# Four fused transformer blocks: q, k and v made three phases ahead, k gathered over two phases, v copied from SBUF to SBUF

### What does this kernel compute?

```python
for layer in (L0_SELF, L0_CROSS, L1_CROSS, L2_SELF, L2_CROSS, L3_SELF, L3_CROSS):
    h = norm(x)                            # L2 normalises after the residual instead
    q, k, v = h @ Wq, src @ Wk, src @ Wv   # src: h, or the context in a CROSS layer; L1 rotates q, k
    s = einsum('bqhd,bkhd->bhqk', q, k) / sqrt(8)      # causal or padding masks in L0_SELF and L2
    x = x + einsum('bhqk,bkhd->bqhd', softmax(s), v) @ Wo + bo
    if layer in (L0_CROSS, L2_CROSS, L3_CROSS):
        x = x + gelu(norm(x) @ W1 + b1) @ W2 + b2      # L2: no norm ahead, one behind
```

### Which lines change?

q, k and v of unit j+3 are made in phase j; turns and norms move ahead as well (TURN_IN 3 to 4, STATS 4 to 6). The store of k goes out in one phase, its gathering read in the next. v no longer goes through DRAM: ScalarE's copy, now a second one, writes it beside its ones and zeros in SBUF, and four transfers move it from there, with the ones and zeros, into a tile of eight buffers in which the 32 weight columns of a head are contiguous. VectorE does both subtractions of the maximum right behind it. Two waits are added to the phases outside the loop.

```diff
-QKV, TURN_IN, STATS = 2, 3, 4
+QKV, TURN_IN, STATS = 3, 4, 6
...
-        v_ones = sb("v_ones", [P, RING, 2, 32, HEADS // 2])
+        v_rows = sb("v_rows", [P, FAR, 2, HEADS // 2, V_COLUMNS])      # FAR = 8, V_COLUMNS = 32
+        v_ones = sb("v_ones", [P, FAR, 2, HEADS // 2, V_COLUMNS])
...
-                        sp.dma_start(rows[:, KV_HOME::SLOTS, :], qkv_rows[:, c, 1:3, :]).then_inc(kv_written[c].sem, 16)
-                    sp.wait_ge(kv_written[c].sem, kv_written[c].at(r, j))
-                    sp.dma_start(k_slots[:, c, :, :], k_windows(c)).then_inc(k_landed[c].sem, 16)
-                    for e in range(2):
-                        sp.dma_start(v_ones[64 * e:64 * e + 64, c, :, HD * e:HD * e + HD, :],
-                                     v_home[:, :, 64 * e:64 * e + 64]).then_inc(v_landed[c].sem, 16)
+                def rows_out(r, j):
+                    c, f = j % RING, j % FAR
+                    ...
+                    sp.dma_start(k_rows(c)[:, K_HOME:], qk_rows[:, c, 1, :]).then_inc(k_written[c].sem, 16)
+                    ...
+                    for e in range(2):
+                        for b in range(2):
+                            sp.dma_start(v_ones[64 * e:64 * e + 64, f, b, :, :], v_rows[64 * b:64 * b + 64, f, e, :, :]) \
+                                .then_inc(v_landed[f].sem, 16)
+                def spread(r, j):
+                    c = j % RING
+                    sp.wait_ge(k_written[c].sem, k_written[c].at(r, j))
+                    sp.dma_start(k_slots[:, c, :, :], k_windows(c)).then_inc(k_landed[c].sem, 16)
...
                 def phase(r, j, this, following):
-                        spread(r, j + QKV)
+                    if exists(r, j + QKV - 1):
+                        spread(r, j + QKV - 1)
+                    if exists(r, j + QKV):
+                        rows_out(r, j + QKV)
...
-                    nc.scalar.copy(qkv_rows[:, j % RING, :, :], ps_wide[:, 0:3 * P]
-                                   .rearrange("p (n t) -> p n t", t=P)).then_inc(rows_ready.sem, 1)
+                    nc.scalar.copy(qk_rows[:, j % RING, :, :], ps_wide[:, 0:2 * P].rearrange("p (n t) -> p n t", t=P)) \
+                        .then_inc(rows_ready.sem, 1)
+                    nc.scalar.copy(v_pairs(j % FAR), ps_wide[:, V_COLS].rearrange("p (e h d) -> p e h d", e=2, d=HD)) \
+                        .then_inc(rows_ready.sem, 1)
...
-                                                       v_ones[:, c, b, :, 4 * u + h],
+                                                       v_ones[:, f, b, 4 * u + h, :],
...
                         maxima(r, j)
                         shift(r, j, 0)
+                        shift(r, j, 1)
                     if has_mlp(r, j - DOWN):
                         mlp_residual(r, j - DOWN)
                     if exists(r, j - OUT):
                         residual(r, j - OUT)
                     if rope:
                         rope_products(r, j + QKV)
-                    if exists(r, j):
-                        shift(r, j, 1)
```

More of the change, by code:

```diff
@@ L51 @@
 RING = 4
+FAR = 8
+V_COLUMNS = 4 * HD
 LAG = 1
-QKV, TURN_IN, STATS = 2, 3, 4
+QKV, TURN_IN, STATS = 3, 4, 6
 VALUES, TURN_OUT, OUT = 2, 3, 4
@@ L73 @@
 N_BIAS = 20
-KV_ROW, KV_HOME = 2 * SLOTS * P, SLOTS - 1
+K_ROW, K_HOME = SLOTS * P, (SLOTS - 1) * P
 Q_COLS, K_COLS, V_COLS = slice(0, P), slice(P, 2 * P), slice(2 * P, 3 * P)
@@ L238, in build @@
         ctx_t = sb("ctx_t", [P, STREAMS, P])
-        qkv_rows = sb("qkv_rows", [P, RING, 3, P])
+        qk_rows = sb("qk_rows", [P, RING, 2, P])
+        v_rows = sb("v_rows", [P, FAR, 2, HEADS // 2, V_COLUMNS])
         k_slots = sb("k_slots", [P, RING, SLOTS, P])
-        v_ones = sb("v_ones", [P, RING, 2, 32, HEADS // 2])
-        zeros = sb("zeros", [P, KV_ROW])
-        kv_dram = nc.dram_tensor("kv_dram", (RING, (P + 1) * KV_ROW), F32).ap()
+        v_ones = sb("v_ones", [P, FAR, 2, HEADS // 2, V_COLUMNS])
+        zeros = sb("zeros", [P, K_ROW])
+        k_dram = nc.dram_tensor("k_dram", (RING, (P + 1) * K_ROW), F32).ap()
         row_max = sb("row_max", [P, HEADS])
@@ L313, in build @@
         rope_ready = signal("rope_ready", {L1_CROSS: 1})
-        twice = {n: 32 if n == L1_CROSS else 16 for n in range(LAYERS)}
-        kv_written = [signal(f"kv_written{c}", twice, RING) for c in range(RING)]
+        k_written = [signal(f"k_written{c}", 16, RING) for c in range(RING)]
         k_landed = [signal(f"k_landed{c}", 16, RING) for c in range(RING)]
-        v_landed = [signal(f"v_landed{c}", 32, RING) for c in range(RING)]
+        v_landed = [signal(f"v_landed{c}", 64, FAR) for c in range(FAR)]
         zeroed = sem("zeroed")
@@ L324, in build @@
         gelu_ready = signal("gelu_ready", with_mlp)
-        rows_ready = signal("rows_ready", {n: 1 for n in range(LAYERS) if n != L1_CROSS})
+        rows_ready = signal("rows_ready", {n: 2 for n in range(LAYERS) if n != L1_CROSS})
         rope_v_ready = signal("rope_v_ready", {L1_CROSS: 1})
@@ L344, in k_windows, with k_rows, v_pairs @@
         def k_windows(c):
[L347 to L353, removed]
+            rows = k_dram[c, K_HOME:K_HOME + P * K_ROW]
+            return bass.AP(tensor=rows.tensor, offset=rows.offset,
+                           ap=[[SLOTS * K_ROW, P // SLOTS], [K_ROW - P, SLOTS], [1, SLOTS * P]])
+        def k_rows(c):
+            return k_dram[c, 0:P * K_ROW].rearrange("(p x) -> p x", x=K_ROW)
+        def v_pairs(f):
+            wide = v_rows[:, f, :, :, :]
+            step = wide.ap[1][0] + HD
+            return bass.AP(tensor=wide.tensor, offset=wide.offset, ap=[wide.ap[0], [step, 2], wide.ap[2], [1, HD]])
         x_dram = a["x"].rearrange("(r n two) t c -> r n (two t) c", two=2, n=STREAMS)
@@ L488, in by_parity @@
         def by_parity(cols):
-            return cols.rearrange("p (e d h) -> p h e d", e=2, d=HD)
+            return cols.rearrange("p (e h d) -> p h e d", e=2, d=HD)
         def by_pair(cols):
@@ L514, in _ @@
                 load_constants(sp, 0)
+                def rows_out(r, j):
+                    c, f = j % RING, j % FAR
+                    rope = layer_of(j) == L1_CROSS
+                    if rope:
+                        sp.wait_ge(rope_ready.sem, rope_ready.at(r, j))
+                    else:
+                        sp.wait_ge(rows_ready.sem, rows_ready.at(r, j, 1))
+                    sp.dma_start(k_rows(c)[:, K_HOME:], qk_rows[:, c, 1, :]).then_inc(k_written[c].sem, 16)
+                    if rope:
+                        sp.wait_ge(rope_v_ready.sem, rope_v_ready.at(r, j))
+                    else:
+                        sp.wait_ge(rows_ready.sem, rows_ready.at(r, j))
+                    for e in range(2):
+                        for b in range(2):
+                            sp.dma_start(v_ones[64 * e:64 * e + 64, f, b, :, :], v_rows[64 * b:64 * b + 64, f, e, :, :]) \
+                                .then_inc(v_landed[f].sem, 16)
                 def spread(r, j):
                     c = j % RING
[L520 to L527, removed]
-                        sp.dma_start(rows[:, KV_HOME::SLOTS, :], qkv_rows[:, c, 1:3, :]).then_inc(kv_written[c].sem, 16)
-                    sp.wait_ge(kv_written[c].sem, kv_written[c].at(r, j))
+                    sp.wait_ge(k_written[c].sem, k_written[c].at(r, j))
                     sp.dma_start(k_slots[:, c, :, :], k_windows(c)).then_inc(k_landed[c].sem, 16)
-                    v_home = rows[:, KV_HOME + SLOTS, :].rearrange("(b k) x -> k b x", b=2)
-                    for e in range(2):
-                        sp.dma_start(v_ones[64 * e:64 * e + 64, c, :, HD * e:HD * e + HD, :],
-                                     v_home[:, :, 64 * e:64 * e + 64]).then_inc(v_landed[c].sem, 16)
                 def load_next(r, j, n):
@@ L552, in _ @@
                 for c in range(RING):
-                    sp.dma_start(kv_rows(c).rearrange("p n x -> p (n x)"), zeros[:, :]).then_inc(rows_cleared, 16)
+                    sp.dma_start(k_rows(c), zeros[:, :]).then_inc(rows_cleared, 16)
                 for s in [*range(0, STREAMS, 2), *range(1, STREAMS, 2)]:
@@ L621, in pre_norm_end @@
                     if layer in PRE_NORM:
+                        if isinstance(r, int):
+                            pool.wait_ge(turns_ready.sem, turns_ready.at(r, j - RING - TURN_IN))
                         inverse_root(r, j, pre_norm)
@@ L706, in copy_rows @@
                     act.wait_ge(qkv_ready.sem, qkv_ready.at(r, j))
-                    nc.scalar.copy(qkv_rows[:, j % RING, :, :], ps_wide[:, 0:3 * P]
-                                   .rearrange("p (n t) -> p n t", t=P)).then_inc(rows_ready.sem, 1)
+                    nc.scalar.copy(qk_rows[:, j % RING, :, :], ps_wide[:, 0:2 * P].rearrange("p (n t) -> p n t", t=P)) \
+                        .then_inc(rows_ready.sem, 1)
+                    nc.scalar.copy(v_pairs(j % FAR), ps_wide[:, V_COLS].rearrange("p (e h d) -> p e h d", e=2, d=HD)) \
```

(27 more changed lines are left out.)

### What did one profiled run look like?

The page is one execution under the profiler, slowest core; times in us unless marked ns, Lnnn a source line. Parts: engine busy times, 40 slices in busy tenths (PEclk is TensorE's granted clock), DMA queues, the critical chain, the costliest instruction groups (busy, mean ns, idle before and its releaser), DMA issues.

```text
span 2564.4 us, 98727 instructions
## 1 busy us (share of the span) xinstructions
PE 2276.3 (89%) x37613; PEld 1919.4 (75%) x37613; DVE 1852.0 (72%) x4653; ACT 1657.8 (65%) x2884; POOL 1390.3 (54%) x3557
## 2 busy tenths in 40 slices
PE   2689888999998897999999988899999989799987
PEld 2478776788887776778887777778888877678875
DVE  3368776777777777778776777677777777677863
ACT  0256654778776664677776765477777766467775
POOL 3244334877554433688654443487755543377843
PEclk6799999999999999999999999999999999999999
DMA  6133333333333333333333333333333322333321
GB/s 153 44 91 97 89 89 93 86 94 94 99 98 89 90 88 89 91 91 92 99 98 83 101 90 90 93 86 94 91 100 97 90 79 83 87 90 89 93 76 44
DMA packets 354629, 231.55 MB, mean 90 GB/s; under 512 B 151456, under 2 KB 295584, under 8 KB 354144
## 3 DMA queue, kind: packets, MB, share of 16 engines
q1 hardware_dynamic: 349152, 222.07, 30.4%
q10 hardware_dynamic: 4128, 1.65, 0.3%
q0 software_dynamic: 864, 1.28, 0.3%
HBM read 159.87 MB, written 65.01 MB: 88 GB/s over the span
## 4 chain that ended last, share of the span: by engine, by line
PE 34%; POOL 25%; issue 21%; DMA 13%; DVE 3%; SPq 2%; POOLq 1%; ACT 1%; DVEq 0%; ACTq 0%
DMA kv_dram<-qkv_rows 6%; PE ps_scores_t L825 6%; DMA k_slots<-kv_dram 6%; PE ps_out L813 5%; PE ps_scores L788 5%; PE ps_turn L873 3%; POOL x_bias L660 3%; PE ps_wide L895 3%; POOL pre_rstd L604 2%; POOL post_rstd L604 2%; PE ps_turn L878 2%; POOL post_normed L641 2%; POOL x L644 2%; PE ps_wide L853 2%; PE ps_wide L854 2%
## 5 line engine op out<-in xcount | busy, mean ns | idle before, releaser
L1118 DVE TENSOR_REDUCE row_max<-ps_scores 128x16 f32<-128x1024 f32 x448 | 548.6, 1224 | 444.1 <-PE ps_scores L788 259.4
L727 ACT ACTIVATE probs<-ps_scores_t 128x512 f32<-128x512 f32 x896 | 535.4, 598 | 168.0 <-PE ps_scores_t L825 165.8
L1124 DVE TENSOR_TENSOR shifted<-ps_scores,row_max 128x512 f32<-128x512 f32 x896 | 611.8, 683 | 16.0 <-issue 0.6
L825 PE MATMUL ps_scores_t<-ident,shifted 128*128 128x128 f32 x3584 | 572.9, 283 | 15.9 <-ACT probs L727 15.1
L788 PE MATMUL ps_scores<-k_slots,qkv_rows 32*64 32x256 f32 x7168 | 317.4, 409 | 200.4 <-DMA k_slots<-kv_dram 150.5
L717 ACT COPY pv_sb<-ps_out 128x256 f32<-128x256 f32 x448 | 167.1, 373 | 461.0 <-PE ps_out L813 458.0
L825 PEld LDWEIGHTS ps_scores_t<-ident,shifted 128*128 128x128 f32 x3584 | 398.5, 143 | 55.4 <-issue 21.6
L813 PEld LDWEIGHTS ps_out<-probs,v_ones 128*32 128x32 f32 x14336 | 278.6, 151 | 146.9 <-issue 146.9
L813 PE MATMUL ps_out<-probs,v_ones 128*32 128x64 f32 x14336 | 343.1, 237 | 4.8 <-issue 3.7
L788 PEld LDWEIGHTS ps_scores<-k_slots,qkv_rows 32*64 32x64 f32 x7168 | 108.9, 132 | 291.7 <-issue 195.6
L707 ACT COPY qkv_rows<-ps_wide 128x384 f32<-128x384 f32 x384 | 184.3, 480 | 132.8 <-PE ps_wide L863 129.2
(11 more groups left out here) (170 smaller groups left out, 4530.9 us busy)
## 6 DMA issues: line engine op xcount, KB each, us to landing
k_slots<-kv_dram SPq DMA_DIRECT2D x448, 256.0 KB, 3.0
kv_dram<-qkv_rows SPq DMA_DIRECT2D x384, 128.0 KB, 2.2
v_ones<-kv_dram SPq DMA_DIRECT2D x896, 32.0 KB, 2.6
kv_dram<-qkv_rows SPq DMA_DIRECT2D x128, 64.0 KB, 1.7
x_in<-in_x SPq DMA_DIRECT2D x64, 64.0 KB, 1.9
ctx_in<-in_ctx SPq DMA_DIRECT2D x64, 64.0 KB, 1.9
out<-x SPq DMA_DIRECT2D x64, 64.0 KB, 1.7
kv_dram<-zeros SPq DMA_DIRECT2D x4, 512.0 KB, 7.1
```

The costliest lines, as they stand in the source:

```text
L727: nc.scalar.activation(probs[:, u, :, :], ps_scores_t[:, :] .rearrange("p (h t) -> p h t", h=4), ACT.Exp, scale=SCALE).then_inc(probs_read ...
L825: ins = nc.tensor.transpose(ps_scores_t[:, h * P:(h + 1) * P], shifted[:, j % 2, u, h * P:(h + 1) * P], ident[:, :])
L1118: v.tensor_reduce(row_max[:, :].rearrange("p (g n) -> p g n", n=SLOTS), ps_scores[:, :, 0:256].rearrange("p g (n k) -> p g n k", k=LEN), A ...
L1124: v.tensor_tensor(shifted[:, j % 2, u, :].rearrange("p (g n k) -> p g n k", n=SLOTS, k=LEN), ps_scores[:, 2 * u:2 * u + 2, 0:256].rearrang ...
```

### How long did it take before?

| | before |
|---|---|
| median of three runs | 2578.21 us |
| profiled execution, its own time and its span | 2566.47 us, 2564.4 us |
| TensorE matmul, weight load busy | 2276.3, 1919.4 us |
| VectorE, ScalarE, GpSimd busy | 1852.0, 1657.8, 1390.3 us |
| values matmuls L813, their weight loads | 343.1, 278.6 us |
| k_slots read, time from issue to landing | 3.0 us |
| k and v store, time from issue to landing | 2.2 us |
| v_ones read, time from issue to landing | 2.6 us |
| DMA queue's wait for the store, ahead of the read (L530) | 784.9 us in 448 waits |
| granted TensorE clock | 0.967 of full speed |

### What was predicted before the run?

The prediction took TensorE to bound the kernel where the change acts. Its terms, 100 + 15 + 10 + 20 - 10 - 5 = 130 us off 2578, gave 2448 us, range 2375 to 2515.

### Did it help?

Change in run time: -8.4%.

The kernel after takes 2359.36 us (median of four runs, 2358.46 to 2360.91), beside 2574.41 us before: 215 us or 8.4% less, ratio 0.9165 with a 95% interval of 0.9145 to 0.9186. The gain was forecast, but as 130 us; the time lies 16 us under the range.

A forecast was written before the change was run, and what follows sets the result against it.

The forecast's parts named there:

- the price of the lead: q, k, v made a phase earlier: 100 us for k, 10 for normalised inputs, less 5 for filling.
- the wait for k: TensorE's wait for k before the scores: nearly all of 150.5 us goes as a wait, 100 us counted as gain.
- the inputs: TensorE's wait for normalised inputs: normalising further ahead removes it, counted as 10 us of gain.
- a longer filling: At the start, the deeper pipeline adds a filling phase, counted as 5 us of cost.
- not all comes back: Where k waits are worst, VectorE is busy 45.1 of 64 us, so perhaps two thirds of TensorE's idle time closes.
- wait for shifted scores: Both shifts right behind the maximum free the score banks earlier: 15 of TensorE's 29.7 us of waiting gained.
- values matmuls: On TensorE, contiguous weights may shorten the 343 us of value matmuls, counted as 20 us of gain.
- ScalarE's second copy: One ScalarE copy becomes two, 61 us more over 384 times, mostly slack; charged as 10 us of cost.
- The rival that I priced at 2630 us: Split copy delays ScalarE, 61 us land on TensorE, four v transfers make k late: 2630 us; slower had 0.07.

### Why was the prediction right in direction and too small?

**The main cause: the third phase of lead.** With q, k, v (and the turns and norms ahead of them) made earlier in the kernel before, so that q, k, v are three phases ahead, and nothing else of the change, the time went from 2574.14 to 2398.66 us, 175.5 of the 215 us. With the lead taken from the kernel after, and the DMA queue kept from waiting for the store, 2358.87 us became 2746.54 us. k passes through two transfers between its copy and its use: the store took a median of 2.2 us from issue to landing and the gathering read 3.0 us, in a phase of 5.7 us. With two phases, TensorE waited 150.5 us for k; with the lead alone 38.9 us, and 10.9 us with the whole change. The prediction named this mechanism rightly. How much the earlier turns and norms carry of it wasn't tried; TensorE's waits for normalised inputs were 21.9 us in all before.

The Trainium skill, in "DMA: Bandwidth & Descriptors", section "Anatomy of one DMA", puts a fixed cost of about 2 us on a transfer (it describes one issued by GpSimd), most of it until the last byte is confirmed; the 1.7 us that this case's 64 KB stores, issued by SyncE, took in all is somewhat under it.

**The step that failed: the price of the lead.** The sum gave the earlier making of q, k, v 100 us for the wait for k and 10 for the inputs, less 5 for a longer filling: 105 us. It was worth 175.5 us by itself: TensorE's idle time fell by 122 us (2564.4 - 2276.3 to 2397.2 - 2231.1), and its busy time by 45 us, for which the sum had nothing. That is 70 of the 85 us by which the forecast fell short. The rest of the change was counted at 15 + 20 - 10 = 25 us and gave 40.

The 100 us came from the argument that not all comes back: two thirds of the idle time, because VectorE is busy 45.1 of 64 us where TensorE is busy 48.9. VectorE bounded nothing there: in about the same stretch after, it is busy 50.1 of 64 us while TensorE's matmuls rose from 875 to 1179 and its busy time to 60.1 us. Here a busy engine beside an idle one was no limit. The sum's terms against the profiles of the kernel before and the kernel after:

| term | predicted | measured in the two profiles |
|---|---|---|
| k's wait | -100 us | -139.6 us (150.5 to 10.9) |
| wait for shifted scores | -15 | -29.3 (29.7 to 0.4) |
| wait for normalised inputs | -10 | -17.4 (11.6 + 10.3 to 4.5) |
| second exponential's bank (wait for probs) | 0 | -9.6 (15.1 to 5.5) |
| new waits for x (VectorE 36.9, GpSimd 13.5 more) | 0 | +50 |
| TensorE's idle time in all | -125 | -147.1 |
| values matmuls | -20 | -48.5 by their own line; about 20 us of time |
| other matmuls, same count | 0 | -27 by their own lines |
| TensorE's busy time in all (overlaps counted once) | -20 | -59.5 |
| ScalarE's second copy | +10 | not seen |
| filling | +5 | the start is an estimated 34 us faster (within the rows above) |

That the idle time came within 22 us of the forecast is in part luck: the four waits were under-counted by 71 us together, and new waits of 50 us, which the sum does not have, stood against that. One reading was off without changing a term: TensorE is not the busiest engine in each stretch of 64 us, for in the first one VectorE is busy 22.9 us and TensorE 17.0.

**The missing term: the clock and the start.** TensorE was also slower where it waited much. In the first stretch of work, 64 to 128 us, it was granted 0.71 of full speed before, a mean between its two levels of 0.5 and 1.0 (1.2 and 2.4 GHz), having idled for 23 of 64 us; after, 0.93, and 0.97 with the lead alone. Over the whole run the granted clock rose from 0.967 to 0.985, and to 0.983 with the lead alone. An estimate from these means: the clock fell short of full speed by 85 us before (0.033 of 2564 us) and by 41 us with the lead alone (0.017 of 2397 us), 44 us less, beside the 45 us of busy time that went, at the same matmuls and the same strided weights. About half of the 44 us lies between 64 and 192 us; the rest is in later stretches, most of them granted 0.95 to 0.97. Not every wait had its price: in the kernel before TensorE idled for some 8 us from 832 to 896 us, at full clock. No run varied the clock alone, so its share of the 45 us is an estimate. I had charged the deeper pipeline 5 us for filling. Instead the light phases of the start, where little work hid the two transfers of k, gained most for their length: 26 of the 448 units had their scores by 192 us instead of 19.5.

**The weights and the shifts.** The values matmuls were under-counted in busy time (48.5 us by their own line, not 20) and about right in time: with strided weights in the kernel after they took 41 us more and the kernel 20 us more (2379.50 against 2359.36 us; 18.9 us more than a kernel with contiguous weights and the shifts apart on the same chip). The other 20 us did not reach the end: TensorE's whole busy time rose by 35 us, as matmuls overlap, and its idle time fell by 13 us. The Trainium skill, "SBUF — State Buffer", section "Door 1: The DMA port swizzle", says that SBUF is read in lines of 16 bytes and that each access to a new line pays a penalty; weights 32 bytes apart change line at each element, and 151 against 110 ns a load agrees. Joining the shifts, for which I counted 15 us, gave nothing: with the second shift back in its old place the kernel took 2360.60 us, the waits only changing from x to shifted scores.

**The rival that I priced at 2630 us was half right.** It was that four v transfers crowd the DMA queue and ScalarE's split copy delays what is behind it. (Its 61 us on 2578 would make 2639; it does not say where the other 9 went.) The four v transfers do crowd the queue: with the read of k ahead of them, so that the queue waited for the store in each phase, the kernel took 2764.09 us, though q, k, v were three phases ahead. What saves the change is that the queue hardly waits for the store (21.2 us in the whole run, against 775.4), and not that the hops are a phase apart: with the read in the store's phase, but behind the v transfers, it took 2358.87 us. ScalarE's split copy, the other half of that rival, delayed nothing that shows; TensorE's wait for probs even fell, from 15.1 to 5.5 us.

**What remains.** Of the 215 us the lead alone gives 175. The other 40 are what the rest of the change adds on top of it: about 20 us from the weights, and k's wait from 38.9 to 10.9 us, for which no run shows which part brought it. Without the third phase the rest of the change is a loss: with q, k, v two phases ahead it took 2746.54 us, 172 us more than the kernel before on the same chip.

### What carries over to other kernels?

Where the bounding engine waits for a chain of transfers, price the wait with what hangs on it: here making q, k and v a phase earlier gave back 122 us of idle time and, at a higher granted clock, 45 us of busy time. Don't discount the gain because another engine looks busy in the same stretch; ask whether its work would still fit if the wait were gone. And before a transfer is split into more issues, add up what the issuing queue does and waits for in a phase: a wait of 1.73 us in the mean, ahead of some 2.5 us of issues, turned 2359 us into 2764. The rest of this change, those four transfers among it, lost 172 us with two phases of lead and won 40 with three.

### What of the hardware was not expected

- Four transfers of 64 partitions by 1 KB hold the issuing SyncE for about 2.4 us (2.38 to 3.20 in the stretches read). With 3.6 us of issuing in a phase (0.56 + 2.48 + 0.52) and 1.73 us of waiting for the store (775.4 / 448), the issuer had little left of the 6.2 us that a phase of that kernel took; TensorE was busy for 5.2 (2327.0 / 448).
- Weight loads of 128x32 float32 took 151 ns with a step of eight elements and 110 ns when contiguous, in three kernels each.
- Two subtractions of 128x512 back to back overlap a little: 896 of them at a mean of 686 ns were 577.4 us busy, against 611.8 us at 683 ns when other work stood between; a pair took 1.29 us in the stretch read.
